# Three score buffers for self attention's first maxima, VectorE's weight splits moved, and cross attention's first step reordered

## The chip, the cores and the metric

The kernel runs on one core of a Trainium2 chip. A core has TensorE (PE, matmuls into PSUM, the accumulator memory), VectorE (DVE), ScalarE (ACT), GpSimd (POOL) and SyncE (SP), which issues nearly all of this kernel's DMA transfers. Each engine runs its own instructions in order and waits on semaphores that the others raise. The metric is the device time of one launch in microseconds (us); lower is better.

## The reference

One block of a diffusion transformer: self attention over 4 batches of 1024 rows of width 256, cross attention to 77 context rows of width 192, and a feed forward layer, each with a residual. Attention has 16 heads of 64, with rotary positions on queries and keys.

```python
def _attn(xq, ctx, wq, wkv, wo, bo):
    q = _heads(xq @ wq)
    k, v = jnp.split(ctx @ wkv, 2, axis=-1)
    k = _heads(k)
    v = _heads(v)
    ...
    q = _rope(q, sq, cq)
    k = _rope(k, sk, ck)
    sim = jnp.einsum('bhnd,bhmd->bhnm', q, k) * DH ** (-0.5)
    a = jax.nn.softmax(sim, axis=-1)
    o = jnp.einsum('bhnm,bhmd->bhnd', a, v)
    o = o.transpose(0, 2, 1, 3).reshape(xq.shape[0], xq.shape[1], MID)
    return o @ wo + bo
...
attn_in = _adaln(x, cond, ln1_w, ln1_b, g1_w, g1_b, b1_w, b1_b)
x = _attn(attn_in, attn_in, sa_wq, sa_wkv, sa_wo, sa_bo) + x
cross_in = _adaln(x, cond, ln1_w, ln1_b, g1_w, g1_b, b1_w, b1_b)
ctx_n = _ln(context, ca_lnc_w, ca_lnc_b)
x = _attn(cross_in, ctx_n, ca_wq, ca_wkv, ca_wo, ca_bo) + x
ffn_in = _adaln(x, cond, ln2_w, ln2_b, g2_w, g2_b, b2_w, b2_b)
h = jax.nn.gelu(ffn_in @ ff_w1 + ff_b1, approximate=False)
x = h @ ff_w2 + ff_b2 + x
```

`_adaln` is a layer norm whose scale and shift are computed from `cond` by two small products (the gate products). The inputs are float32.

## The kernel before

Three stages follow one another, each a block of its own with a barrier at its end: self attention, cross attention, feed forward. An engine's program is written out by hand, so the order of the code within an engine is the order in which it runs; only the semaphores tie engines together.

**Numbers in two parts.** Weights, normalised rows, queries and keys are used as a float16 high part and a float16 low part. ScalarE makes the high part by a copy (`weights_high`, `high`), VectorE or GpSimd the low part by a subtraction (`weights_low`, `low`), and a product is three float16 products (`split_product`).

**Self attention** works on one pair of heads of one batch at a time (32 such steps, index j or g). For each it projects keys (i = 0) and queries (i = 1) in halves (`project`, evacuated by `evacuate_kq` to `raw`), swaps neighbouring rows by two DMAs (`swap`), rotates on VectorE (`multiply`, `rotated`), splits (`high`, `low`), and keeps the difference of the two key halves in `kd` (`key_differences`). Then, for each of 8 tiles t of 128 queries, the row maximum of the scores is found in a trick of two products: `differences` (PE) puts the product with the key differences in PSUM, `rises` (ACT) takes its positive part, `bases` (PE) writes the product with the first key half to the same PSUM place, and `maxima` (DVE) adds the rise and takes the maximum, in two instructions, one for each head. For step 0 nothing else can be done meanwhile, and these first maxima alternate between two PSUM buffers, `ps_t` and `ps_s[1]` (`max_banks`, `rise_of`). The maxima are turned to a row by a transpose (`turn[1]` is half of `ps_t`), read by `row` (ACT), spread by a small DMA (`line`, SP) and subtracted from the scores by `shift`. From then on the steps overlap: maxima of step g+1 with scores, exponentials and values of step g.

**Before the first maxima** VectorE splits the key and query weights (units 0 to 3), computes the context's variances, rotates keys and queries of step 0, splits the value weights (units 4 and 5), and does the context's inverse roots. GpSimd makes the low parts of the first batch's normalised rows, then those of step 0's keys and queries (line 427), then the context's normalised rows `cs` (lines 430 and 435), whose transposes (`context_transposes`, into `ps_o`) TensorE does ahead of the last base product.

**At self attention's end** the last head pair is divided, split, and multiplied by `wo`; `residual` adds x, SP stores each of 8 tiles, and VectorE then makes the low parts of three pieces of cross attention's weights (`following_low` 5 to 7). Then comes the barrier (line 78).

**Cross attention** starts with the context's keys and values for all pairs, evacuated from the same six banks of `ps_s` and `ps_o`, with the projections of queries 0 to 2 between them into `ps_t`, and TensorE's gate products for the feed forward's norm (`ps_gate`, in `ps_o`), whose tables VectorE makes from `cond` (`tables`). Each of its 32 steps is then `bases`, `values` of the step before, the transpose of the maxima, `scores`, `totals`, `shift` and the projection of step g+3. One `reduce_max` over all 1232 scores of a row is `maxima(g)` here. `turned` is the rotation, `low` the low part.

## Time and profile before

| | us |
|---|---|
| three runs | 2147.86, 2151.58, 2152.63 |
| median of the runs | 2151.58 |
| profiled execution, its own time | 2151.02 |
| profiled execution, span | 2149.2 |
| busy PE, DVE, ACT, POOL | 2040.5, 1751.1, 1429.1, 18.1 |
| mean granted TensorE clock | 0.981 of full speed |

The profiled execution's own time is 1.8 us longer than its span. A row of a timeline has the start, the length of the merged instructions together (both us), the engine, the line of the kernel, the operation, the tile written <- the tiles read, their shapes and the count; in brackets stands how long the engine sat idle just before, and what released it. A row of windows has the stretch and its length, then for PE, PE's weight loads, DVE, ACT and POOL the busy us and the number of instructions, then the granted TensorE clock as a share of full speed (1.00 is 2.4 GHz, 0.50 is 1.2 GHz), the DMA engines' busy share and GB/s. SPq is SyncE's issuing of DMAs. Merged rows hide single ends: four instructions in a row of 2.02 us follow each other at about 0.5 us.

### The profile page before, as it was taken

How to read it: one execution, taken by the hardware profiler on the slowest of the kernel's cores; microseconds unless marked ns; L12 is line 12 of the kernel's file. 1: busy time of each engine (PE TensorE's matmuls, PEld its weight loads, DVE VectorE, ACT ScalarE, POOL GpSimd, SP SyncE). 2: the span in 40 equal slices, each digit the busy share in tenths (PEclk: the TensorE clock that was granted, in tenths of full speed). 3: DMA queues.
4: the chain of work that ended last, by engine and by line, in shares of the span. 5: the costliest groups of instructions: out<-in, count | busy, mean ns of one | idle time of the engine just before them, and what ended most of it. 6: DMA issues, size and time to landing. Idle time of an engine off the chain costs nothing. (4 is left out here: it accounts for less than half of the span.)

```text
span 2149.2 us, 43063 instructions
## 1 busy us (share of the span) xinstructions
PE 2040.5 (95%) x17544; PEld 934.3 (43%) x17544; DVE 1751.1 (81%) x2720; ACT 1429.1 (66%) x1844; POOL 18.1 (1%) x16
## 2 busy tenths in 40 slices
PE   4799999999999999999999999999988999979999
PEld 2233333345333334533333453333633455446676
DVE  6899899986999998699989779987588888754754
ACT  4588778774787777577787657786457666652452
POOL 3000000000000000000000000000000000000000
PEclk8899999999999999999999999999998999999999
DMA  6010111011111111111011012021332344333111
GB/s 204 30 40 31 60 40 41 31 60 41 61 41 40 51 41 41 41 60 60 31 41 41 31 51 80 31 56 35 102 113 91 106 145 141 105 101 109 40 40 40
DMA packets 100347, 136.62 MB, mean 64 GB/s; under 512 B 34533, under 2 KB 73399, under 8 KB 100151
## 3 DMA queue, kind: packets, MB, share of 16 engines
q1 hardware_dynamic: 100151, 133.88, 18.9%
q8 instruction: 139, 2.28, 0.4%
q14 instruction: 57, 0.47, 0.1%
HBM read 68.34 MB, written 13.11 MB: 38 GB/s over the span
## 5 line engine op out<-in xcount | busy, mean ns | idle before, releaser
L713 ACT ACTIVATE sa_probs<-sa_ps_s 128x1024 f32<-128x1024 f32 x512 | 496.1, 1022 | 130.9 <-PE sa_ps_s L490 130.8
L505 PE MATMUL sa_ps_o<-sa_probs,sa_v_pair 128*64 128x512 f32 x2048 | 531.0, 609 | 1.4 <-DVE sa_mx L895 1.4
L908 DVE TENSOR_TENSOR sa_acc<-sa_acc,sa_probs 128x1024 f32<-128x1024 f32 x384 | 452.7, 1220 | 19.8 <-ACT sa_probs L713 11.9
L895 DVE CUSTOM_DVE_ANT_0 sa_rise<-sa_ps_t,sa_rise 128x512 f32<-128x512 f32 x504 | 327.3, 687 | 121.8 <-PE sa_ps_t L467 121.6
L483 PE MATMUL sa_ps_s<-scores_or_weights 64*128 64x512 f16 x3072 | 374.8, 376 | 1.5 <-ACT raw_or_keys L687 1.5
L701 ACT ACTIVATE sa_rise<-sa_ps_t 128x1024 f32<-128x1024 f32 x252 | 257.4, 1021 | 140.8 <-PE sa_ps_t L460 139.4
L483 PEld LDWEIGHTS sa_ps_s<-scores_or_weights 64*128 64x128 f16 x3072 | 151.9, 94 | 156.1 <-ACT sa_v_pair L692 6.8
L505 PEld LDWEIGHTS sa_ps_o<-sa_probs,sa_v_pair 128*64 128x64 f32 x2048 | 115.8, 135 | 149.8 <-issue 126.8
L460 PE MATMUL sa_ps_t<-sa_kd,scores_or_weights 64*128 64x512 f16 x504 | 99.3, 389 | 19.3 <-ACT scores_or_weights L697 6.8
L460 PEld LDWEIGHTS sa_ps_t<-sa_kd,scores_or_weights 64*128 64x128 f16 x504 | 25.2, 93 | 201.1 <-issue 163.1
L467 PE MATMUL sa_ps_t<-scores_or_weights 64*128 64x512 f16 x504 | 98.1, 385 | 11.3 <-ACT sa_rise L701 11.2
L490 PE MATMUL sa_ps_s<-sa_m_line,sa_m_ones 32*128 32x512 f16 x1024 | 101.3, 385 | 0.0
L687 ACT ACTIVATE raw_or_keys<-sa_ps_t 128x512 f32<-128x512 f32 x118 | 71.1, 603 | 32.6 <-PE sa_ps_t L55 32.6
L908 DVE TENSOR_TENSOR sa_acc<-sa_probs 128x1024 f32<-128x1024 f32 x64 | 75.5, 1221 | 9.1 <-ACT sa_probs L713 6.4
L873 DVE TENSOR_TENSOR raw_or_keys<-raw_or_keys,ropeC 128x1024 f32<-128x1024 f32 x64 | 78.0, 1219 | 5.3 <-DMA sa_swp<-raw_or_keys 5.3
L55 PE MATMUL ca_ps_t<-xT_hi,scores_or_weights 128*64 128x512 f16 x512 | 80.6, 396 | 0.0
L2113 ACT ACTIVATE ff_hid<-ff_ps_h,ff_b_col 128x1024 f32<-128x1024 f32 x32 | 35.6, 1113 | 62.3 <-PE ff_ps_h L43 61.4
L878 DVE TENSOR_TENSOR raw_or_keys<-raw_or_keys,sa_swp 128x1024 f32<-128x1024 f32 x62 | 75.7, 1221 | 1.1
L874 DVE TENSOR_TENSOR sa_swp<-sa_swp,ropeS 128x1024 f32<-128x1024 f32 x62 | 75.5, 1218 | 0.0
L55 PE MATMUL ca_ps_t<-scores_or_weights,ca_o_hi 128*64 128x256 f16 x800 | 74.7, 284 | 0.0
L887 DVE TENSOR_TENSOR scores_or_weights<-raw_or_keys,scores_or_weights 128x1024 f16<-128x1024 f32 x62 | 73.8, 1191 | 0.4 <-ACT scores_or_weights L697 0.4
L697 ACT ACTIVATE scores_or_weights<-raw_or_keys 128x1024 f16<-128x1024 f32 x64 | 67.4, 1054 | 9.8 <-DVE raw_or_keys L878 9.8
(338 smaller groups left out, 3656.2 us busy)
## 6 DMA issues: line engine op xcount, KB each, us to landing
sa_swp<-raw_or_keys SPq DMA_DIRECT2D x124, 256.0 KB, 2.4
sa_inv<-sa_scratch SPq DMA_DIRECT2D x128, 128.0 KB, 2.9
ca_swp<-raw_or_keys SPq DMA_DIRECT2D x64, 256.0 KB, 2.4
ca_inv<-ca_scratch SPq DMA_DIRECT2D x64, 256.0 KB, 3.9
sa_xs<-in_x SPq DMA_DIRECT2D x4, 1024.0 KB, 5.7
sa_xr<-in_x SPq DMA_DIRECT2D x4, 1024.0 KB, 6.8
x_after_cross<-scores_or_weights SPq DMA_DIRECT2D x32, 128.0 KB, 2.2
ff_xr<-x_after_cross SPq DMA_DIRECT2D x4, 1024.0 KB, 6.3
```

Source lines behind the costliest of these rows:

```text
L55: ins = pe.matmul(out[part], lhs[a][lhs_at(k)][:, part], rhs[b][rhs_at(k)], start=(start and i == 0), stop=(stop and i == len(terms) - 1))
L460: ins = pe.matmul(max_banks(j, t)[:, half(x)], hi[rows(x), j % 3, 1, t * P:(t + 1) * P], kd[rows(x), j % 2, :], start=True, stop=True)
L467: ins = pe.matmul(max_banks(j, t)[:, half(x)], hi[rows(x), j % 3, 1, t * P:(t + 1) * P], hi[rows(x), j % 3, 0, 0:HALF], start=True, stop=True)
L483: pe.matmul(ps_s[c][:, half(x)], k[rows(x), s, 0, ks], q[rows(x), s, 1, half(c)], start=(n == 0), stop=False)
L490: ins = pe.matmul(ps_s[c][:, half(x)], m_ones[quarter, :], m_line[quarter, :], start=False, stop=True)
L505: ins = pe.matmul(ps_o[rows(x), half(c)], v_pair[:, kt, rows(x)], probs[:, kt % 2, c, half(x)], start=(kt == 0), stop=(kt == NK - 1))
L701: act.activation(rise_of(j, t), max_banks(j, t), ACT.Relu).then_inc(s_rise, 1)
L713: act.activation(probs[:, kt % 2, c, :], ps_s[c][:, :], ACT.Exp, scale=float(DH) ** -0.5).then_inc(s_p, 1)
L873: dve.tensor_tensor(raw[:, i, :], raw[:, i, :], ropeC[:, :], ALU.mult).then_inc(s_mul[i], 1)
L878: dve.tensor_tensor(raw[:, i, :], raw[:, i, :], swapped(j, i)[:, :], ALU.add).then_inc(s_rot[i], 1)
L895: dve.tensor_tensor_reduce(out=larger, in0=max_banks(j, t)[:, half(x)], in1=larger, scale=1.0, scalar=-3.0e38, op0=ALU.add, op1=ALU.max, a ...
L908: dve.tensor_tensor(acc[:, c, :], before, probs[:, kt % 2, c, :], ALU.add).then_inc(s_acc[c], 1)
```

## The change

It has five parts.

1. **First maxima.** A third PSUM buffer, `ps_o`, joins `ps_t` and `ps_s[1]`, with a third place for the rises; TensorE issues the differences of tile t+2 after the bases of tile t (before: t+1). Tile 2's wait for step 1's evacuated keys, which lie in `ps_o`. `context_transposes` come after the eighth base product. ScalarE evacuates step 1's keys both after rise 1, its queries after rises 3 and 4.
2. **VectorE's work before the first maxima.** The first value weight's low part and the context's roots move ahead of the rotation, the second one behind maximum 1. The low parts of step 0's keys and queries go from GpSimd to VectorE, ahead of the maxima. GpSimd's work on the context waits for the second base product. ScalarE makes the first key weight's high part between the norm's high parts, and the value weights' high parts between evacuations.
3. **SyncE** spreads the first row of maxima before it waits for the output bias's low part.
4. **Self attention's end.** `following_low` 5 to 7 come ahead of the residuals.
5. **Cross attention's first step.** TensorE does `bases(0)` ahead of the projection of step 2, and the gate products after step 0's projection of step 3. VectorE does `maxima(0)` ahead of `turned(1)`, and `tables` ahead of `maxima(1)`.

```diff
@@ self attention
         def max_banks(j, t):
-            return ps_s[1][:, :] if j == 0 and t % 2 else ps_t[:, :]
+            return (ps_t, ps_s[1], ps_o)[t % 3 if j == 0 else 0][:, :]
         def rise_of(j, t):
-            return probs[:, 0, 0, :] if j == 0 and t % 2 else rise[:, :]
+            return (rise[:, :], probs[:, 0, 0, :], probs[:, 0, 1, :])[t % 3 if j == 0 else 0]
...
             swap(1, 1)
+            line(0)
             sp.wait_ge(s_blo, 1)
             sp.dma_start(bo_rows[1:2, :], bo_low[1:2, :]).then_inc(s_brow, 16)
-            line(0)
...
-            for i in range(2):
-                pool.wait_ge(s_hi[i], 1)
-                pool.tensor_tensor(lo[:, 0, i, :], raw[:, i, :], hi[:, 0, i, :], ALU.subtract).then_inc(s_lo[i], 1)
+            pool.wait_ge(s_base, 2)
             pool.wait_ge(s_cst, 7)
...
                 bases(0, t)
-                if 1 <= t < TT - 1:
+                if t == 1:
+                    pe.wait_ge(s_kq_r[0], 4)
+                    differences(0, 2)
+                if 1 <= t < TT - 2:
                     maxima_free(0, t - 1, 2)
-                    differences(0, t + 1)
-                if t == TT - 2:
-                    pe.wait_ge(s_kq_r[0], 4)
-                    context_transposes()
+                    differences(0, t + 2)
+            maxima_free(0, 5, 2)
+            context_transposes()
...
@@ scalar
                 norm_high(0, n)
-            for n in range(4):
+                if n == 0:
+                    weights_high(0)
+            for n in range(1, 4):
                 weights_high(n)
-            for i in range(2):
-                for c in range(2):
-                    evacuate_kq(0, i, c)
+            evacuate_kq(0, 0, 0)
+            evacuate_kq(0, 0, 1)
+            weights_high(4)
+            evacuate_kq(0, 1, 0)
             act.wait_ge(s_cst, 3)
             act.activation(c_root[:], c_var[:], ACT.Sqrt).then_inc(s_croot, 1)
-            weights_high(4)
+            evacuate_kq(0, 1, 1)
             weights_high(5)
...
                 rises(0, t)
-                if 1 <= t < 5:
-                    evacuate_kq(1, (t - 1) // 2, (t - 1) % 2)
+                if t == 1:
+                    for c in range(2):
+                        evacuate_kq(1, 0, c)
+                if t in (3, 4):
+                    evacuate_kq(1, 1, t - 3)
...
@@ vector
             context_variances()
+            weights_low(4)
+            context_roots()
             dve.wait_ge(s_rope, 32)
...
-            weights_low(4)
-            weights_low(5)
-            context_roots()
+            for i in range(2):
+                low(0, i)
             for t in range(TT):
                 maxima(0, t)
+                if t == 1:
+                    weights_low(5)
...
+            for n in range(5, len(following)):
+                following_rest(n)
+                following_low(n)
             dve.wait_ge(s_x, 16 * B)
             for t in range(TT):
                 residual(B - 1, t)
-            for n in range(5, len(following)):
-                following_rest(n)
-                following_low(n)
...
@@ cross attention, tensor
-            for j in range(3):
+            for j in range(2):
...
             pe.wait_ge(s_cev, 4 * PAIRS // 2)
-            pe.wait_ge(s_par, 16 * 8)
...
+            pe.wait_ge(s_low, 1)
+            pe.wait_ge(s_hi, 1)
+            bases(0)
+            for c in range(2):
+                pe.wait_ge(s_q_r, 2 + c + 1)
+                project(2, c)
...
+                if g == 0:
+                    gate_products()
...
@@ vector
             low_keys(1)
+            maxima(0)
             turned(1)
             low(0)
             for g in range(G):
-                maxima(g)
+                if g == 1:
+                    tables()
+                if g >= 1:
+                    maxima(g)
...
-                if g == 0:
-                    tables()
```

`gate_products` is the loop of 16 products that stood in line, behind its wait for the eight parameter loads.

TensorE during the first maxima, before. Rows with `sa_kd` are differences, the others on the same tile are bases; `sa_ps_t` and `sa_ps_s1` are the buffers.

```order
L460 MATMUL sa_ps_t<-sa_kd,scores_or_weights 128x512 x2
L460 MATMUL sa_ps_s1<-sa_kd,scores_or_weights 128x512 x2
L467 MATMUL sa_ps_t<-scores_or_weights 128x512 x2
L467 MATMUL sa_ps_s1<-scores_or_weights 128x512 x2
L460 MATMUL sa_ps_t<-sa_kd,scores_or_weights 128x512 x2
L467 MATMUL sa_ps_t<-scores_or_weights 128x512 x2
L460 MATMUL sa_ps_s1<-sa_kd,scores_or_weights 128x512 x2
L467 MATMUL sa_ps_s1<-scores_or_weights 128x512 x2
```

And now:

```order
L458 MATMUL sa_ps_t<-sa_kd,scores_or_weights 128x512 x2
L458 MATMUL sa_ps_s1<-sa_kd,scores_or_weights 128x512 x2
L465 MATMUL sa_ps_t<-scores_or_weights 128x512 x2
L465 MATMUL sa_ps_s1<-scores_or_weights 128x512 x2
L458 MATMUL sa_ps_o<-sa_kd,scores_or_weights 128x512 x2
L458 MATMUL sa_ps_t<-sa_kd,scores_or_weights 128x512 x2
L465 MATMUL sa_ps_o<-scores_or_weights 128x512 x2
L458 MATMUL sa_ps_s1<-sa_kd,scores_or_weights 128x512 x2
L465 MATMUL sa_ps_t<-scores_or_weights 128x512 x2
L458 MATMUL sa_ps_o<-sa_kd,scores_or_weights 128x512 x2
```

The differences of a tile stood directly ahead of its own bases; now another tile's bases lie between them.

VectorE between step 0's rotated queries and the first maximum, before (`sa_c_...` are the context's roots, the instructions named ISA are the maxima):

```order
L878 TENSOR_TENSOR raw_or_keys<-raw_or_keys,sa_inv 128x1024
L986 SCALAR_TENSOR_TENSOR sa_wv_lo<-sa_staged,sa_wv_hi 128x1024 x2
L1003 RECIPROCAL sa_c_rstd<-sa_c_root 77x4
L1005 TENSOR_TENSOR sa_c_newton<-sa_c_rstd 77x4
L1007 SCALAR_TENSOR_TENSOR sa_c_newton<-sa_c_newton,sa_c_var 77x4
L1010 SCALAR_TENSOR_TENSOR sa_c_rstd<-sa_c_newton,sa_c_rstd 77x4
L895 ISA sa_rise,sa_mx<-sa_ps_t,sa_rise 128x512
```

And now (the pair on line 893 is `low(0, 0)` and `low(0, 1)`):

```order
L884 TENSOR_TENSOR raw_or_keys<-raw_or_keys,sa_inv 128x1024
L893 TENSOR_TENSOR scores_or_weights<-raw_or_keys,scores_or_weights 128x1024 x2
L901 ISA sa_rise,sa_mx<-sa_ps_t,sa_rise 128x512
L901 ISA sa_mx 128x1
L901 ISA sa_rise,sa_mx<-sa_ps_t,sa_rise 128x512
```

Two weight splits and four small instructions stood there; now two splits of the scores' operands.

TensorE at cross attention's first steps, before. The rows on `ca_gates` are the gate products, those on `k_hi,ca_hi` the bases, that on `ca_mx` the maxima's transpose.

```order
L55 MATMUL ca_ps_t<-xT_lo,scores_or_weights 64x512 x2
L1525 MATMUL ca_ps_o<-ca_condT,ca_gates 128x4 x8
L1456 MATMUL ca_ps_s<-k_hi,ca_hi 128x77 x16
L1540 MATMUL ca_ps_t<-ca_ident,ca_mx 16x128
L1466 MATMUL ca_ps_s<-ca_hi,k_hi 77x512 x2
```

Now the same bases follow the context's values directly (row on `context_or_sums`), and the gate products stand between the projection of step 3 and the bases of step 1:

```order
L43 MATMUL ca_ps_s<-scores_or_weights,context_or_sums 77x512 x24
L1474 MATMUL ca_ps_s<-k_hi,ca_hi 128x77 x16
L55 MATMUL ca_ps_t<-xT_hi,scores_or_weights 64x512 x4
...
L55 MATMUL ca_ps_t<-xT_lo,scores_or_weights 64x512 x2
L1450 MATMUL ca_ps_o<-ca_condT,ca_gates 128x4 x8
L1474 MATMUL ca_ps_s<-k_hi,ca_hi 128x77 x16
L1505 MATMUL ca_ps_o<-ca_probs,v_all 64x512 x4
L1556 MATMUL ca_ps_t<-ca_ident,ca_mx 16x128
```

The 16 gate products moved from ahead of the first bases to ahead of the second.

## Rows read from the trace of the kernel before

**Rows 1.** The page, busy time of each engine.

```profile
PE 2040.5 (95%) x17544; PEld 934.3 (43%) x17544; DVE 1751.1 (81%) x2720; ACT 1429.1 (66%) x1844; POOL 18.1 (1%) x16
```

**Rows 2.** Windows: the first maxima, and what follows them to 100 us.

```profile
42.00:62.00 20.00, 9.66 (x40) 2.34 (x40) 14.62 (x35) 11.09 (x13) 10.66 (x7) 0.50 0.32 113
...
62.00:100.00 38.00, 27.42 (x205) 11.88 (x205) 32.66 (x49) 22.40 (x28) 0.00 (x0) 0.84 0.07 29
```

**Rows 3.** Timeline of TensorE (PE), first maxima: start us, us, instruction, idle before.

```profile
44.31 0.61 PE L460 MATMUL sa_ps_t<-sa_kd,scores_or_weights 64*128 64x512 f16 x2 [6.81 <-ACT scores_or_weights L697]
...
52.89 0.61 PE L467 MATMUL sa_ps_s<-scores_or_weights 64*128 64x512 f16 x2 [1.12 <-ACT sa_probs L701]
...
55.04 0.61 PE L467 MATMUL sa_ps_t<-scores_or_weights 64*128 64x512 f16 x2 [1.12 <-ACT sa_rise L701]
```

**Rows 4.** Timeline of ScalarE (ACT), one rise of the first maxima.

```profile
53.97 1.02 ACT L701 ACTIVATE sa_rise<-sa_ps_t 128x1024 f32<-128x1024 f32 x1 [0.64 <-PE sa_ps_t L460]
```

**Rows 5.** Timeline of VectorE (DVE), from the rope products to the last first maximum.

```profile
33.28 1.23 DVE L873 TENSOR_TENSOR raw_or_keys<-raw_or_keys,ropeC 128x1024 f32<-128x1024 f32 x1 [5.29 <-DMA sa_swp<-raw_or_keys]
...
38.67 3.14 DVE L874 TENSOR_TENSOR sa_inv<-sa_inv,ropeS 128x1024 f32<-128x1024 f32 x1
...
42.99 2.35 DVE L986 SCALAR_TENSOR_TENSOR sa_wv_lo<-sa_staged,sa_wv_hi 128x1024 f16<-128x1024 f32 x2
...
47.65 0.68 DVE L895 CUSTOM_DVE_ANT_0 sa_rise<-sa_ps_t,sa_rise 128x512 f32<-128x512 f32 x1
...
48.26 0.68 DVE L895 CUSTOM_DVE_ANT_0 sa_rise<-sa_ps_t,sa_rise 128x512 f32<-128x512 f32 x1
...
63.41 1.22 DVE L873 TENSOR_TENSOR raw_or_keys<-raw_or_keys,ropeC 128x1024 f32<-128x1024 f32 x1
```

**Rows 6.** Timeline of GpSimd (POOL), the first 60 us.

```profile
18.46 3.38 POOL L423 TENSOR_TENSOR xT_lo<-sa_staged,xT_hi 128x512 f16<-128x512 f32 x3 [0.72 <-ACT xT_hi L757]
...
38.06 2.67 POOL L427 TENSOR_TENSOR scores_or_weights<-raw_or_keys,scores_or_weights 128x1024 f16<-128x1024 f32 x1 [16.22 <-ACT scores_or_weights L697]
...
47.83 3.97 POOL L430 TENSOR_SCALAR sa_cs<-sa_cs,sa_c_mv,sa_c_rstd 77x192 f32<-77x192 f32 x4 [0.50 <-DVE sa_c_rstd L1010]
...
51.89 3.69 POOL L435 TENSOR_TENSOR sa_cs<-sa_cs,sa_crow 77x768 f32<-77x768 f32 x2
```

**Rows 7.** Timeline of VectorE (DVE), the key weights' low parts.

```profile
21.07 2.99 DVE L986 SCALAR_TENSOR_TENSOR sa_wk_lo<-sa_staged,sa_wk_hi 128x1024 f16<-128x1024 f32 x2 [1.64 <-ACT sa_wk_hi L761]
```

**Rows 8.** Timeline of VectorE and ScalarE, end of self attention.

```profile
1533.37 1.42 DVE L928 SCALAR_TENSOR_TENSOR sa_xr<-sa_ps_s,sa_xr 128x256 f32<-128x256 f32 x4 [4.33 <-PE sa_ps_s L55]
...
1537.16 2.35 DVE L1029 SCALAR_TENSOR_TENSOR scores_or_weights<-sa_xs,scores_or_weights 128x1024 f16<-128x1024 f32 x2
...
1529.16 1.99 ACT L772 ACTIVATE scores_or_weights<-sa_xs 128x1024 f16<-128x1024 f32 x2
```

**Rows 9.** Waits of the DMA queue (SPq), end of self attention: us, times, longest.

```profile
SPq L78 <- DMA x_after_self<-sa_xr: 1.2, 1, 1.2
```

**Rows 10.** Timeline of TensorE, start of cross attention.

```profile
1570.31 1.92 PE L1525 MATMUL ca_ps_o<-ca_condT,ca_gates 128*128 128x4 f32 x16 [2.78 <-DMA ca_cols<-in_L_xcond_b_b]
...
1574.15 0.38 PE L1540 MATMUL ca_ps_t<-ca_ident,ca_mx 128*16 128x128 f32 x1 [1.54 <-DVE ca_mx L1779]
...
1577.17 0.65 PE L1473 MATMUL ca_ps_s<-ca_m_line,ca_m_ones 32*77 32x512 f16 x4
...
1592.36 0.28 PE L1540 MATMUL ca_ps_t<-ca_ident,ca_mx 128*16 128x128 f32 x1 [0.81 <-DVE ca_mx L1779]
```

**Rows 11.** Timeline of VectorE, ScalarE and SyncE (SPq), start of cross attention.

```profile
1565.95 1.23 DVE L1767 TENSOR_TENSOR raw_or_keys<-raw_or_keys,ropeC 128x1024 f32<-128x1024 f32 x1 [1.71 <-DMA ca_swp<-raw_or_keys]
...
1563.88 2.02 ACT L1645 ACTIVATE v_all<-ca_ps_s 77x512 f32<-77x512 f32 x4
...
1570.79 1.08 ACT L1603 ACTIVATE raw_or_keys<-ca_ps_t 128x512 f32<-128x512 f32 x2
...
1574.86 0.63 SPq L1319 DMA_DIRECT2D ca_m_line<-ca_m_rows  x1
```

21 lines of the change are left out of this document (11 added, 10 removed).

## The prediction

> **What bounds the kernel now.** I read the page first: TensorE is busy for 95% of the span [rows 1], so a gain must come from a stretch in which it waits. The change touches three: the start up to about 100 us, self attention's end, and cross attention's start. The windows show the first as the largest loss: from 42 to 62 us TensorE is busy 9.66 of 20 us, and at a granted clock of 0.50, that is 1.2 GHz [rows 2]. Then I took the timelines of each engine there. TensorE's bases start every 2.15 us (52.89, 55.04), each after 1.12 us of idle that a rise on ScalarE ends [rows 3]. A rise takes 1.02 us and itself waited 0.64 us for the differences [rows 4]. So the period is a serial loop over two engines: bases, differences, rise, next bases. VectorE needs only 2 x 0.61 = 1.22 us a tile (47.65 to 48.26 for one of two) [rows 5], and the two buffers are not what holds it: it is that the differences of a tile are issued behind the bases of the one before.
>
> **Part 1 and 2, the first maxima.** *Start.* The product with rope's sines took 3.14 us from 38.67; operations of its kind and size take 1.22 to 1.23 [rows 11] (1565.95: 1.23). It ended at 41.81, 1.08 us after GpSimd's low part of 2.67 us from 38.06 ended (40.73) [rows 5, 6]. With that work on VectorE the product takes 1.22 us: the rotation ends 1.93 us earlier, and the first differences start at 44.31 - 1.93 = 42.38 [rows 3]. VectorE then does the two low parts (2.4 us, to 43.5) in the time in which ScalarE makes a high part and a rise. Before, VectorE came to the first maximum at 47.65, held by 2.35 us of value weights from 42.99 and the roots behind them [rows 5]. These go into two holes: one split (1.2 us) and the roots (0.73 us without their stall) lie between 31.2 and 33.1 us, ahead of a wait for the swap that ends at 33.28, after 5.29 us of idle [rows 5]; the other behind maximum 1. The cover of the first is thin; without it the cost is some 0.2 us.
>
> *Pace.* I follow each tile with these durations: rise 0.65 us after the differences start, bases at the rise's end, maximum 0.64 us later if VectorE is free. Maximum 0 starts at 44.75, 1 at 45.97 (VectorE bound). The differences of tile 2 wait for both evacuations of step 1's keys (2 x 0.5 us behind rise 1), to 46.02; rise 2 ends at 47.7, its bases are ready at 48.4. In this hole VectorE does the second split. From there differences are always ahead, the loop has three buffers, and its pace is VectorE's 1.22 us: six tiles from 48.4 to 48.9 end at 55.8 to 56.2. GpSimd, released at 45.6 by the second bases, may hold the split up once: its four operations last 3.97 us together [rows 6], so up to 1.0, on average 0.5 us. I take the later end, 56.1; before, VectorE was done at 63.41 [rows 5]: **-7.3 us**. The ends are -7.7 (no hold-up) and -6.5 (a full hold-up and 0.2 from the first hole, 0.1 a tile of latency).
>
> The context's transposes need GpSimd's six operations, 7.75 us from the first to the last end before (47.83 to 55.58) [rows 6]; from 45.6 that is 53.4, with one split between them 54.5, and the last maximum's transpose is due at 56.2: hidden, with 0.4 us to spare behind 1.3 us of transposes.
>
> *What follows* up to the next differences is one chain on VectorE from its row at 63.41 (rotation of step 1), whose swaps are issued by 51 us: it moves as a whole. **Part 3** frees the row's DMA from a wait behind the bias's low part; TensorE's shift waited for it by 0.1 to 0.2 us: **-0.1 us**.
>
> *Key weights.* ScalarE now makes the first high part 3.6 us earlier, behind the first of the norm. Before, VectorE idled 1.64 us for it, and its two low parts took 2.99 us from 21.07 [rows 7], while GpSimd's three ran to 21.84 [rows 6]: the first took 1.8 us instead of 1.15. Now VectorE can ask at 19.4, but the two engines' operations seem to exclude each other as at 38.67, and TensorE needs both the fourth norm part and the second weight part. From 19.6 there are two operations of 1.12 us left on GpSimd and two of 1.15 on VectorE in whatever order: 19.6 + 4.5 = 24.1, before 24.06. **0 us**; were they free of each other, up to -1.2.
> The Trainium skill says the same in "SBUF — State Buffer", section "Who interferes with whom": a VectorE instruction with two SBUF inputs contends with a GpSimd instruction that reads SBUF, and the later one is blocked for the whole of the other. By that rule this edit gives 0, against 1.2 us by ScalarE's times alone; the row at 38.67, blocked until 40.73, agrees with it.
>
> **Part 4, self attention's end.** The three low parts now start when ScalarE's high parts allow (first row of two from 29.16 ends at 31.15 [rows 8]; the three end at about 1532.8), and the first residual waited for TensorE until 1533.37 after 4.33 us of idle: they fit with 0.5 us to spare. VectorE then ends with the eight residuals near 1536.1 (four take 1.42) instead of 1537.16 + 2.35 = 1539.51. But the barrier also waits for the last store: SyncE's own wait for it took 1.2 us after the last issue [rows 9], to about 1538.9. So of the 3.4 us only about **-0.55 us** come out; bounds 0 and -0.9.
>
> **Part 5, cross attention's first step** (times on the old clock). The gate products waited for their parameters until 1570.31, and took 1.92 us; bases(0) stood behind them, and the maxima's transpose came at 1574.15 [rows 10]. Now bases(0) start when ScalarE has evacuated the last values, 1563.88 + 2.02 = 1565.90 [rows 11], and maxima(0) end at 1567.9. But VectorE did `turned(1)` at 1565.95 [rows 11]; it now begins 1.9 us later, takes 3.6 us, and `low(0)` behind it ends at 1572.6. ScalarE's evacuation of projection 2 waits for that low part (it was at 1570.79, two in 1.08 us [rows 11]): it ends at 1573.75. The transpose needs its bank and comes at 1573.8, a gain of 0.35. That is lost again on SyncE: swap(2) waits for the same evacuation, its two issues take 1.1 us, and the row's DMA stands behind them: 1574.95 instead of 1574.86 [rows 11], and its packets behind 512 KB. The shift, at 1577.17 before, comes 0.1 to 0.5 later: +0.2. From the shift TensorE does not idle until 1592, when it waited 0.81 us for maxima(2) [rows 10]. Into this unbroken stretch the gate products are put: +1.92, of which the 0.81 is absorbed. Sum +0.2 + 1.92 - 0.81 = **+1.3 us**. Bounds: the gate's 1.92 twice as long in the half clock and no slack, +4.0; the shift 1.5 us earlier and the slack used, -0.4.
>
> **Sum.** -7.3 - 0.1 + 0 - 0.55 + 1.3 = -6.65 us. Against the profiled execution's 2151.02 us that is 2144.4; it is 0.56 us below the median of the runs shown (2151.58), so I say **2144.6 us**. Its own range, from the ends of the terms, is 2142.4 to 2147.0.
>
> **Rivals.**
> A. *The first cross step gains.* If the shift's chain were freed and gate products and bases(0) (1.92 + 0.4) fell out of it, part 5 gives -1.9: total -9.85, 2141.2. For it: before, both stood in line ahead of maxima(0). Against: the evacuation behind `turned(1)` and TensorE's unbroken work after the shift.
> B. *GpSimd and VectorE are free of each other at 19 us.* TensorE starts 1.2 us earlier and all with it: total -7.85 - 0.4, 2142.8. Against: the row at 38.67.
> C. *The pace stays.* If ScalarE's rises stay the loop, only the 1.93 us of the start come out: -1.93 - 0.1 - 0.55 + 1.3 = -1.3, 2149.7. Against: nothing but order joins a rise to the last bases. Nearly the same time results if GpSimd's operations each wait for one of VectorE's (six times 1.1 more): the transposes then end near 61.3, -1.6 in total, 2149.4.
> D. *Slower: TensorE's clock.* Over 42 to 62 us it was at 1.2 GHz; from 62 to 100 its mean was 0.84, with 27.42 us busy [rows 2]. If with the new idle pattern it stayed at 0.50 there, the work takes 27.42 x 0.84/0.50 = 46.1, 18.6 more; the 10.6 us of idle hide at most that: +8.0 and in total +1.4, 2152.4. It decides from the point where over 6.65 us are lost, some 17 us of work at the lower level beyond the old. Against: the stretch after the first maxima keeps its order.
>
> **How the numbers follow.** Forecast 0.58, A 0.12, B 0.13, C and its like 0.13, D 0.04. The range 2141.0 to 2149.5 holds the forecast, B, most of A and half of C. A measurement here tells 0.2%, 4.3 us, from no change. Beyond it lie A, B and nine tenths of the forecast: faster 0.76; within it the rest, C and part of D: 0.21; slower 0.03.
>
> **What would show it.** Right: the differences start near 42.4; the maxima's starts lie 1.22 us apart from tile 2 on; the maxima's transpose at 56.1; TensorE's first projection still at 24.2; in cross attention `turned(1)` right behind `maxima(0)`, shift to shift no gain, gate products without idle on both sides. Wrong: a pace over 1.5 us a tile, TensorE waiting for the context's rows, a shift in cross attention that comes over 1 us earlier relative to the barrier, or a clock of 0.50 beyond 85 us.

## The result and the profile after

The changed kernel takes 2142.40 us (median of six runs, 2137.29 to 2143.38) against 2151.48 us for the kernel before beside it (six runs, 2147.86 to 2153.32): a ratio of 0.996, 95% interval 0.9949 to 0.9971. That is 9.1 us less, 6 to 11 by the interval. The profiled execution took 2141.59 us with a span of 2139.5 (before 2151.02 and 2149.2), 9.4 us less. The prediction said 2144.6 us, from terms that add up to 6.65 us less; the time lies inside its range, 2.2 us below its value, and nearer to rival A's 2141.2. The traces show below that it is not rival A's mechanism that brought it there.

The page's busy times, and two windows that answer to [rows 2]. The first ends 8 us earlier than its fellow, since the first maxima do, and the second follows it:

```profile
PE 2036.9 (95%) x17544; PEld 933.9 (44%) x17544; DVE 1750.6 (82%) x2722; ACT 1428.3 (67%) x1844; POOL 14.9 (1%) x14
...
40.00:54.00 14.00, 8.59 (x32) 1.64 (x32) 12.74 (x31) 10.79 (x13) 8.17 (x6) 0.50 0.59 203
54.00:92.00 38.00, 28.02 (x211) 12.85 (x211) 32.70 (x49) 22.40 (x28) 0.00 (x0) 0.87 0.07 29
```

TensorE now works for 61% of the first window instead of 48%, and VectorE for 91% of it: VectorE has become the engine that bounds the first maxima. The clock behind them is no lower than before (0.87 against 0.84), so rival D fell.

TensorE during the first maxima (columns as in [rows 3]). `sa_kd` marks differences:

```profile
41.94 0.61 PE L458 MATMUL sa_ps_t<-sa_kd,scores_or_weights 64*128 64x512 f16 x2 [4.81 <-ACT scores_or_weights L697]
...
45.56 0.61 PE L458 MATMUL sa_ps_o<-sa_kd,scores_or_weights 64*128 64x512 f16 x2 [0.37 <-ACT raw_or_keys L687]
...
47.29 0.61 PE L465 MATMUL sa_ps_o<-scores_or_weights 64*128 64x512 f16 x2 [0.69 <-ACT sa_probs L701]
...
49.30 0.61 PE L458 MATMUL sa_ps_o<-sa_kd,scores_or_weights 64*128 64x512 f16 x2 [0.49 <-DVE sa_mx L901]
...
55.49 0.38 PE L582 MATMUL sa_ps_t<-sa_ident,sa_mx 128*16 128x128 f32 x1 [0.18 <-DVE sa_mx L901]
```

Where the bases waited 1.12 us for each rise [rows 3], the waits now end by VectorE's maxima (`sa_mx`): a buffer comes free, the rises are ahead. The transpose, due at 56.1 in the prediction, is at 55.49. VectorE in the same stretch, answering to [rows 5]:

```profile
32.83 1.23 DVE L879 TENSOR_TENSOR raw_or_keys<-raw_or_keys,ropeC 128x1024 f32<-128x1024 f32 x1 [0.26 <-DMA sa_swp<-raw_or_keys]
...
38.23 1.22 DVE L880 TENSOR_TENSOR sa_inv<-sa_inv,ropeS 128x1024 f32<-128x1024 f32 x1
...
44.32 0.69 DVE L901 CUSTOM_DVE_ANT_0 sa_rise<-sa_ps_t,sa_rise 128x512 f32<-128x512 f32 x1 [1.26 <-PE sa_ps_t L465]
...
46.77 1.22 DVE L992 SCALAR_TENSOR_TENSOR sa_wv_lo<-sa_staged,sa_wv_hi 128x1024 f16<-128x1024 f32 x1
47.94 0.69 DVE L901 CUSTOM_DVE_ANT_0 sa_probs<-sa_ps_o,sa_probs 128x512 f32<-128x512 f32 x1
...
49.17 0.69 DVE L901 CUSTOM_DVE_ANT_0 sa_rise<-sa_ps_t,sa_rise 128x512 f32<-128x512 f32 x1
...
55.36 1.22 DVE L879 TENSOR_TENSOR raw_or_keys<-raw_or_keys,ropeC 128x1024 f32<-128x1024 f32 x1
```

The sine product takes 1.22 us (3.14 before). The stall of 5.29 us ahead of the rope product has shrunk to 0.26: the moved split and the roots fill it. From 47.94 a tile starts every 1.23 us, and the maxima end at 55.36 against 63.41. GpSimd, answering to [rows 6], with the norm's three low parts and the first of the context's operations:

```profile
18.30 5.34 POOL L423 TENSOR_TENSOR xT_lo<-sa_staged,xT_hi 128x512 f16<-128x512 f32 x3 [0.73 <-ACT xT_hi L757]
...
46.29 1.00 POOL L428 TENSOR_SCALAR sa_cs<-sa_cs,sa_c_mv,sa_c_rstd 77x192 f32<-77x192 f32 x1
47.28 1.58 POOL L428 TENSOR_SCALAR sa_cs<-sa_cs,sa_c_mv,sa_c_rstd 77x192 f32<-77x192 f32 x1
```

Self attention's end, VectorE and TensorE, answering to [rows 8]:

```profile
1523.78 2.35 DVE L1035 SCALAR_TENSOR_TENSOR scores_or_weights<-sa_xs,scores_or_weights 128x1024 f16<-128x1024 f32 x2
1526.05 1.41 DVE L934 SCALAR_TENSOR_TENSOR sa_xr<-sa_ps_s,sa_xr 128x256 f32<-128x256 f32 x4
...
1532.11 4.65 PE L43 MATMUL ca_ps_s<-context_or_sums,raw_or_keys 128*128 128x308 f16 x24 [4.46 <-PEq L78]
```

In this execution the residuals start straight behind the splits, without a wait for TensorE: the splits held them. TensorE idles 4.46 us over the barrier where it idled 4.29. TensorE at cross attention's start, answering to [rows 10]: the first transpose of the maxima, the first shift, the gate products, and the fourth transpose. Below it stands the same work as a window of 30 us, first of the kernel before and then of after:

```profile
1564.98 0.27 PE L1556 MATMUL ca_ps_t<-ca_ident,ca_mx 128*16 128x128 f32 x1 [4.75 <-ACT raw_or_keys L1621]
...
1567.97 0.65 PE L1491 MATMUL ca_ps_s<-ca_m_line,ca_m_ones 32*77 32x512 f16 x4 [0.30 <-DMA ca_m_line<-ca_m_rows]
...
1571.43 1.95 PE L1450 MATMUL ca_ps_o<-ca_condT,ca_gates 128*128 128x4 f32 x16
...
1591.43 0.28 PE L1556 MATMUL ca_ps_t<-ca_ident,ca_mx 128*16 128x128 f32 x1
```

```profile
1566.00:1596.00 30.00, 24.87 (x217) 10.65 (x213) 23.14 (x26) 14.36 (x23) 0.00 (x0) 0.89 0.35 107
```

```profile
1557.00:1587.00 30.00, 24.88 (x225) 11.06 (x227) 22.86 (x25) 14.11 (x23) 0.00 (x0) 0.94 0.33 107
```

TensorE waits 4.75 us for the evacuation of projection 2, the shift comes no earlier relative to the work ahead of it, and the gate products stand in unbroken work: all three as predicted. The mean granted clock of the stretch is not: 0.94 against 0.89.

**Where the 9.7 us of the span come from**, read from the two traces as the distance of the same instruction: 0.46 at the first projection, 2.4 at the first differences, 8.06 at the first maxima's transpose, 7.9 at the transpose of every later step of self attention. It is 7.3 at the first residual, 7.7 at the barrier, 9.05 at the end of the context's values, where no instruction was changed, 9.2 at the shift, 8.9 at the fourth transpose, 10.0 at the tenth. So the stretch from the barrier on gave 2 us net, and it had to be found out whether they belong to the change.

### The profile page after: what moved, and what is told of

It reads as the page before. It is cut to its first block and busy times, and to the rows that moved or that the text cites. A ratio compares the mean times of both kernels' runs of the same rounds, so it can differ in the third digit from the quotient of the medians.

```text
span 2139.5 us, 43064 instructions
## 1 busy us (share of the span) xinstructions
PE 2036.9 (95%) x17544; PEld 933.9 (44%) x17544; DVE 1750.6 (82%) x2722; ACT 1428.3 (67%) x1844; POOL 14.9 (1%) x14
```

## The experiments

Each was timed beside the kernel before on the same chip, and ratios are to that. The anchors: P is TensorE's first projection, D its first differences, M the end of the first maxima on VectorE, R the first residual, B TensorE's first product of cross attention, V the end of the context's values, S the first shift and T4 the fourth transpose of cross attention.

**1. The start alone.** Parts 1 to 3 of the change, and nothing of parts 4 and 5.

```diff
-            for n in range(5, len(following)):
-                following_rest(n)
-                following_low(n)
             dve.wait_ge(s_x, 16 * B)
             ...
+            for n in range(5, len(following)):
+                following_rest(n)
+                following_low(n)
```

(and cross attention as before)

> Only the start of self attention is changed (three score buffers, the order of VectorE, GpSimd and ScalarE there, the earlier line DMA); self attention's end and cross attention are as before. Theory S (the whole loss of time is at the start): the distance at the anchors settles at 7.9 us, as in the trace of the changed kernel from 80 us on, and the time is 7.9 us below the kernel before, about 2143.6; the 9.1 us of the whole change then need another 1.2 from elsewhere. Theory K (the granted clock gives the rest): the distance up to the barrier at self attention's end is 7.9 us, and what the total differs from that by goes with the mean granted clock of each run and not with the edit. Rival A (cross attention's first step gains about 1.9 us): this kernel stays 1 to 2 us slower than the whole change. The prediction's own terms give -7.4 us, 2144.1.

Measured: 2142.78 against 2149.33 us, ratio 0.9969 (0.9957 to 0.9981), 6.7 us less, 4.1 to 9.2. D to M is 13.4 us, as in the changed kernel. The start carries most of the gain. Whether the rest is real these times can't say, since their interval holds 8 us as well as 6. The expectation of 7.9 us at the anchors missed in this pair: at M the distance to the kernel before is 9.02 us, at R 6.77. From M to R, where hardly an instruction was moved, the fourteen traces of this document take 1470.0 to 1472.8 us, so a distance to one trace of another kernel carries an uncertainty of more than 2 us by the end of self attention.

**2. Cross attention alone.** Part 5 of the change on the kernel before.

```diff
+            maxima(0)
             turned(1)
             low(0)
             ...
-            ins.then_inc(s_gate, 1)
+            bases(0)
             ...
+                if g == 0:
+                    gate_products()
```

> Only cross attention's first step is reordered. The prediction's term: +1.3 us, about 2152.8. From the trace of the changed kernel with the clock's part taken out: +1.95 for the gate products, -0.88 of slack at maxima(2) used, -0.15 at the shift, so +0.9 us, about 2152.4. Rival A: -1.9 us, 2149.6. In the trace: the maxima's transpose between 0.3 us later and 0.3 us earlier relative to the last product of the context's values; the gate products directly behind the projection of step 3.

```profile
1574.41 0.37 PE L1547 MATMUL ca_ps_t<-ca_ident,ca_mx 128*16 128x128 f32 x1 [4.75 <-ACT raw_or_keys L1612]
...
1580.99 1.95 PE L1441 MATMUL ca_ps_o<-ca_condT,ca_gates 128*128 128x4 f32 x16
...
1593.06 0.28 PE L1547 MATMUL ca_ps_t<-ca_ident,ca_mx 128*16 128x128 f32 x1
```

Measured: ratio 1.0000 (0.9990 to 1.0011), which excludes neither +1.3 nor -1.9 us. From the shift (1577.42) to the second transpose (1585.12) it took 7.70 us, 6.38 in the kernel before: 1.3 us more for 1.95 us of gate products. But the granted clock of the two stretches is not the same, 0.92 here and 0.82 there, and the section on the prediction takes this up. From there to the fourth transpose (1600.99) 15.87, before 16.75.

**3. Self attention's end alone.** Part 4 on the kernel before, the diff of experiment 1 the other way round.

> Only self attention's end is changed: the three low parts of cross attention's weights ahead of the residuals. The prediction's term: -0.55 us (bounds 0 and -0.9). Theory from the trace of the changed kernel: the three low parts end 0.6 us after TensorE's first output is ready, so the first residual and all stores come 0.6 us later, and what VectorE's earlier end gives back leaves +0.2 us at the barrier. In the trace: first residual at about 1533.97 instead of 1533.37, TensorE's first product of cross attention at 1540.03 instead of 1539.84; the total +0.2, which the times alone cannot tell.

VectorE, then TensorE's first product behind the barrier:

```profile
1531.56 2.35 DVE L1029 SCALAR_TENSOR_TENSOR scores_or_weights<-sa_xs,scores_or_weights 128x1024 f16<-128x1024 f32 x2
1534.03 1.42 DVE L928 SCALAR_TENSOR_TENSOR sa_xr<-sa_ps_s,sa_xr 128x256 f32<-128x256 f32 x4
...
1540.10 5.99 PE L43 MATMUL ca_ps_s<-context_or_sums,raw_or_keys 128*128 128x308 f16 x24 [3.89 <-PEq L78]
```

Measured: ratio 1.0003 (0.9994 to 1.0011). The expectation missed: the splits end at 1533.9, just as TensorE's output is ready, and TensorE idles 3.89 us over the barrier instead of 4.29. From residual to barrier it is 6.07 us, before 6.47. So part 4 gives 0.40 us where the splits fit, and what I had read from the changed kernel's trace, that they never do, does not hold: of the seven traces with all three splits ahead, only that one and experiment 8's have residuals that follow the splits without a wait, with TensorE idle for 4.46 and 4.22 us.

**4. The changed kernel again.**

> The changed kernel once more, beside the three others. Theory K: its times spread over some 5 us and go with the mean granted clock of each run (0.001 of the mean clock is 4.3 us at half clock, so up to 2.1 us of work lost), and a second trace has the same distances at the anchors (-7.9 up to self attention's end, +0.2 at the barrier) but other lengths of the half-clock episodes in cross attention, where the first trace gained 1.3, 0.7 and 1.1 us. Rival: the same episodes come again with the same lengths, since they depend on the kernel's own idle times; then they belong to the change.

VectorE and TensorE at self attention's end:

```profile
1526.37 1.42 DVE L934 SCALAR_TENSOR_TENSOR sa_xr<-sa_ps_s,sa_xr 128x256 f32<-128x256 f32 x4 [0.26 <-PE sa_ps_s L55]
...
1532.45 4.80 PE L43 MATMUL ca_ps_s<-context_or_sums,raw_or_keys 128*128 128x308 f16 x24 [3.90 <-PEq L78]
```

Measured: 2140.39 us, ratio 0.9958 (0.9945 to 0.9971). The same program, and this time VectorE waits 0.26 us for TensorE and the barrier costs 3.90. D is at 40.91 (41.94 in the first trace), for a reason that the last section shows. From B to V it takes 23.80 us, 23.65 in the first trace: the short length came again, as the expectation's rival had it. The twelve timed runs of this kernel go with the mean granted clock of each: those at 0.986 and 0.987 took 2137.29 to 2141.59 us, those at 0.982 and 0.983 took 2143.23 to 2143.92. So a spread of 6 us in one and the same program goes with the clock.

**5. Two buffers again,** with VectorE's and GpSimd's moves kept.

```diff
-            return (ps_t, ps_s[1], ps_o)[t % 3 if j == 0 else 0][:, :]
+            return ps_s[1][:, :] if j == 0 and t % 2 else ps_t[:, :]
             ...
-                    differences(0, t + 2)
+                    differences(0, t + 1)
```

> The changed kernel, but self attention's first maxima use two buffers again and the differences of tile t+1 stand behind the bases of tile t, as before; all moves of VectorE, ScalarE and GpSimd stay. Theory S (the pace is set by the order and the buffers): the first two maxima start at the changed kernel's places, and from tile 2 on they come every 2.15 us: six tiles from about 6.4 us behind the first differences, the end about 18.4 us behind them where the changed kernel needs 13.4; so 5 us slower than the changed kernel, about -4 us against the kernel before. Rival P (VectorE's moves alone give most of it, since VectorE was late with the first maximum): the end 15 us or less behind the first differences, within 1.5 us of the changed kernel.

TensorE:

```profile
49.34 0.61 PE L465 MATMUL sa_ps_s<-scores_or_weights 64*128 64x512 f16 x2 [1.12 <-ACT sa_probs L699]
...
51.49 0.61 PE L465 MATMUL sa_ps_t<-scores_or_weights 64*128 64x512 f16 x2 [1.12 <-ACT sa_rise L699]
...
60.00 0.38 PE L580 MATMUL sa_ps_t<-sa_ident,sa_mx 128*16 128x128 f32 x1 [1.41 <-DVE sa_mx L899]
```

The period of 2.15 us and its 1.12 us of idle are back, to the hundredth. M is 18.16 us behind D (18.4 expected, 13.42 in the changed kernel). Measured: 2147.96 us, ratio 0.9980 (0.9970 to 0.9991); 4.3 us less than before, 4 expected.

**6. Three buffers only,** the other half: the new order on TensorE and ScalarE's evacuations, nothing moved on VectorE or GpSimd.

```diff
+            return (ps_t, ps_s[1], ps_o)[t % 3 if j == 0 else 0][:, :]
             ...
+                    differences(0, t + 2)
```

> The kernel before with the three score buffers, the new order of differences and bases, and ScalarE's order of evacuations that they need; VectorE, GpSimd and the rest are as before, so VectorE comes to the first maximum 3.3 us behind the first differences. Theory S: eight tiles at 1.22 us from there, the last maximum ends 13.2 us behind the first differences instead of 19.1 (before), so -5.9 us, about 2 us slower than the changed kernel. Rival C (ScalarE's rises keep the pace): over 1.5 us a tile, the end over 15.5 us behind the first differences, a gain of under 3.6 us.

VectorE:

```profile
47.21 0.68 DVE L900 CUSTOM_DVE_ANT_0 sa_rise<-sa_ps_t,sa_rise 128x512 f32<-128x512 f32 x1
...
54.99 0.69 DVE L900 CUSTOM_DVE_ANT_0 sa_rise<-sa_ps_t,sa_rise 128x512 f32<-128x512 f32 x1
...
57.43 1.22 DVE L878 TENSOR_TENSOR raw_or_keys<-raw_or_keys,ropeC 128x1024 f32<-128x1024 f32 x1
```

D at 43.87, M at 57.43: 13.56 us, a pace of 1.28 a tile, where 19.10 had been. Measured: ratio 0.9964 (0.9950 to 0.9978), 7.7 us less, 4.7 to 10.8, where 5.9 were expected. Rival C is dead: the order and the third buffer, changed together, are worth 5.5 us at M; with them the moves add 1.9 of the sine product and 0.1 here; without them, as experiment 5 shows, 1.9 and 0.9.

**7. The key weights' high part late again.**

```diff
-                if n == 0:
-                    weights_high(0)
-            for n in range(1, 4):
+            for n in range(4):
                 weights_high(n)
```

> The changed kernel, but ScalarE makes the first key weight's high part behind all four of the norm again. The prediction's term for this edit was 0 (up to -1.2). From the traces (first projection at 23.75, 23.78 and 23.83 with it, 24.21, 24.11 and 24.08 without it) it is worth 0.35 us: TensorE's first projection here at 24.1, everything behind it 0.35 us later than in the changed kernel; GpSimd's three low parts take 3.38 us again instead of 5.34. The times can't tell this from nothing.

GpSimd:

```profile
18.42 3.38 POOL L423 TENSOR_TENSOR xT_lo<-sa_staged,xT_hi 128x512 f16<-128x512 f32 x3 [0.73 <-ACT xT_hi L757]
```

GpSimd's three low parts take 3.38 us again instead of 5.34, and P is at 24.16, as in the five traces without the edit (24.08 to 24.21); the eight with it have 23.75 to 24.05. So the edit gives 0.3 us. Measured: ratio 0.9964 (0.9952 to 0.9977), which tells nothing of such a size.

The same trace bears on cross attention, which it leaves as in the changed kernel. Windows from the shift to the second transpose, in the kernel before, in the changed kernel and here:

```profile
1577.17:1583.55 6.38, 6.38 (x55) 2.45 (x53) 4.06 (x8) 4.55 (x6) 0.00 (x0) 0.82 0.07 27
```

```profile
1567.97:1575.57 7.60, 7.60 (x69) 4.13 (x69) 5.51 (x9) 4.55 (x6) 0.00 (x0) 0.94 0.18 72
```

```profile
1569.70:1578.04 8.34, 8.34 (x71) 4.38 (x69) 5.50 (x9) 4.66 (x6) 0.00 (x0) 0.85 0.16 63
```

The order of the work is that of the changed kernel, and the length differs from it by 0.74 us with the granted clock, 0.85 against 0.94.

**8. low(0) ahead of turned(1)** in cross attention, on the changed kernel: an attempt at a better one.

```diff
             maxima(0)
-            turned(1)
             low(0)
+            turned(1)
             ...
-            high(1)
             for c in range(2):
                 evacuate_q(2, c)
             ...
                 row(g)
+                if g == 0:
+                    high(1)
             ...
+                if g == 0:
+                    line(0)
                 if g + 2 < G:
                     swap(g + 2)
```

> The changed kernel, but in cross attention VectorE does low(0) ahead of turned(1), ScalarE evacuates projection 2 and the first row ahead of high(1), and SyncE spreads the first row ahead of the swap of step 2. Theory W (TensorE waits there only because the evacuation of projection 2 stands behind turned(1) and low(0)): the 4.75 us that TensorE waited for it shrink to about 1.1, the maxima's transpose comes 6 us instead of 9.2 us behind the last product of the context's values, the shift 3.3 us earlier, and the kernel is 3 us faster than the changed one, about 2139. Rival V (the chain of the swap of step 2 and VectorE binds): TensorE waits later for step 2's queries or its maxima, and of the 3.3 us at most 1 is left at the fourth transpose. Rival K: the clock is at half for longer, since TensorE has less work before the shift, and takes 1 to 2 us back.

TensorE, then the same 30 us as a window:

```profile
1561.56 0.27 PE L1559 MATMUL ca_ps_t<-ca_ident,ca_mx 128*16 128x128 f32 x1 [1.23 <-ACT raw_or_keys L1624]
...
1564.97 0.41 PE L1494 MATMUL ca_ps_s<-ca_m_line,ca_m_ones 32*77 32x512 f16 x4 [1.72 <-DMA ca_m_line<-ca_m_rows]
...
1581.27 0.28 PE L1559 MATMUL ca_ps_t<-ca_ident,ca_mx 128*16 128x128 f32 x1 [0.83 <-DVE ca_mx L1801]
```

```profile
1557.00:1587.00 30.00, 25.85 (x247) 11.76 (x249) 24.84 (x28) 16.49 (x25) 0.00 (x0) 1.00 0.40 120
```

The wait is 1.23 us instead of 4.75, S comes 9.10 us behind V (12.21 in the changed kernel), and, against rival K, the clock stays at 2.4 GHz through the stretch. Of the 3.1 us 2.3 are left at T4, behind a new wait of 0.83 for the third maxima. Measured: 2140.74 us, ratio 0.9951 (0.9933 to 0.9968), against 0.996 and 0.9958 of the changed kernel: in the right direction, and not told apart.

**9. The gate products in TensorE's wait,** on the changed kernel.

```diff
+            gate_products()
             pe.wait_ge(s_low, 2)
             ...
-                if g == 0:
-                    gate_products()
```

> The changed kernel, but TensorE does the gate products in the 4.75 us in which it waits ahead of the first maxima's transpose of cross attention, not behind the projection of step 3. Theory G (their 1.95 us lie in TensorE's unbroken stretch, 0.9 of it used by slack): the transpose and the shift stay where they are, the second transpose comes 1.7 us earlier, and at the fourth about 1.0 us is left, since TensorE then waits 0.9 us for the third maxima; so 1 us faster than the changed kernel. Rival D (the gate's parameters arrive too late): the gate products end after 1565 on the changed kernel's clock, and the shift is later by as much. Rival K: the length of the half-clock episode behind the wait changes by 3 us and hides the difference.

TensorE:

```profile
1563.83 2.31 PE L1450 MATMUL ca_ps_o<-ca_condT,ca_gates 128*128 128x4 f32 x16 [0.92 <-DMA ca_cols<-in_L_xcond_b_b]
...
1585.02 0.28 PE L1557 MATMUL ca_ps_t<-ca_ident,ca_mx 128*16 128x128 f32 x1 [0.41 <-DVE ca_mx L1796]
```

The parameters are there in time, S stays (12.23 us behind V), the second transpose comes 1.65 us earlier than in the changed kernel, T4 1.2. At the 27th transpose nothing is left (287.75 us behind V; 287.81). Measured: ratio 0.9951 (0.9937 to 0.9965).

**10. Two splits ahead of the residuals, one behind,** on the changed kernel.

```diff
-            for n in range(5, len(following)):
+            for n in (5, 6):
             ...
                 residual(B - 1, t)
+            following_rest(7)
+            following_low(7)
```

> The changed kernel, but at self attention's end only two of the three low parts stand ahead of the residuals, the third behind them. Theory R (three splits end 0.6 us too late): the first residual comes 0.6 us earlier relative to the steps before it, the last store too, and TensorE's first product of cross attention 0.6 us earlier. Rival: VectorE's end, now 1.2 us later against the residuals, sets the barrier and takes it back (it would end 1.5 us ahead of the last store's landing). The times can't tell 0.6 us; the trace can.

VectorE and TensorE:

```profile
1525.80 1.42 DVE L934 SCALAR_TENSOR_TENSOR sa_xr<-sa_ps_s,sa_xr 128x256 f32<-128x256 f32 x4 [1.41 <-PE sa_ps_s L55]
...
1531.86 5.01 PE L43 MATMUL ca_ps_s<-context_or_sums,raw_or_keys 128*128 128x308 f16 x24 [3.88 <-PEq L78]
```

VectorE now has 1.41 us to spare, and the barrier costs 3.88 us, which the changed kernel reaches too where its splits fit (3.90 in experiment 4). It only takes out the execution in which they don't. Measured: ratio 0.9942 (0.9926 to 0.9958).

**11. All together:** experiments 8 and 10, the gate products between the first scores and the first shift, the tables ahead of `turned(2)`.

```diff
+                if g == 0:
+                    gate_products()
                 pe.wait_ge(s_line, 16 * (g + 1))
                 shift()
             ...
+                if g == 0:
+                    tables()
                 if g + 2 < G:
                     turned(g + 2)
```

> The changed kernel with low(0) ahead of turned(1) as in the run above, one low part behind the residuals at self attention's end, the gate products between the first scores and the first shift of cross attention (where TensorE waited 1.72 us for the row's DMA), and the tables ahead of turned(2), so that the values of step 0 don't wait for them. Expected against the changed kernel: -0.6 at self attention's end, -3.1 at the shift plus up to 0.3 for the gate, -1.95 behind it less 0.5 to 1.5 that TensorE then waits for maxima that the swap of step 3 holds: in all -3 to -4.5 us, about 2137 to 2138. Rival V (VectorE's chain binds at once): no more than the run with low(0) first gave.

TensorE:

```profile
1565.48 1.95 PE L1455 MATMUL ca_ps_o<-ca_condT,ca_gates 128*128 128x4 f32 x16
...
1574.15 0.28 PE L1561 MATMUL ca_ps_t<-ca_ident,ca_mx 128*16 128x128 f32 x1 [1.40 <-DVE ca_mx L1803]
```

S is 9.2 us and T4 31.84 us behind V (12.2 and 35.67 in the changed kernel's first trace), so 3.8 us are won in cross attention's first steps, of which 2.5 are left at the 27th transpose (285.26 us behind V). There it proves little: two of the five traces with the old order of cross attention have 285.5 and 285.6 at the same place, the other three 288.7 to 289.8. Measured: 2139.82 us, ratio 0.9941 (0.9929 to 0.9954), the lowest median of the changed kernels; its interval still overlaps that of the changed kernel. That it is the better one is shown for cross attention's first steps only.

**12. The kernel before again.** After experiment 4 it was open whether the 1.3 us between B and V belong to the change.

> The kernel before once more, for a second trace of it. It gives what the same kernel varies by at the anchors. Theory S: first differences to the end of the first maxima 19.10 us, second evacuation's swap to the first differences 14.1 us, barrier 6.47 us behind the first residual, first shift of cross attention 12.3 us behind the end of the context's values, fourth transpose at 34.9 to 37.7 us behind it. Open: from the barrier to the end of the context's values the four traces with the old order of cross attention took 25.0 to 25.2 us and seven of nine with the new order 23.6 to 24.0 (two 25.0), with the same instructions in that stretch. If that is chance, a short one (under 24.1) can come here too; if it belongs to the new order, this one takes 25.0 to 25.2 again.

```profile
1540.52 6.06 PE L43 MATMUL ca_ps_s<-context_or_sums,raw_or_keys 128*128 128x308 f16 x24 [4.29 <-PEq L78]
```

The 24 products take 6.06 us, as in the first trace, where 4.65 and 4.80 were read in the changed kernel. B to V is 25.06. Measured: 1.0002 (0.9992 to 1.0011), the kernel against itself. D to M is 19.12 and R to B 6.47, both as before; S comes 12.69 us behind V instead of 12.35, T4 34.92 instead of 35.48.

## Why the prediction was right, and where it missed

**Part 1 and 2, the start: right, and 0.3 us too small.** The start term held: from the swap's issue to the first differences it is 14.1 us in four traces with the old order of VectorE's work (14.4 in experiment 12), 12.2 to 12.3 in the traces with the new one, 1.9 less (1.93 said). From D to M the prediction had 13.7 us and the traces 13.42, against 19.10. The 0.3 is the hold-up that I had put in at 0.5: the split at 46.77 took its 1.22 us although a GpSimd operation was running (46.29 to 47.29). Experiments 5 and 6 show each half to do what was claimed. That the rises' length did not set the loop is shown: rival C fell, though the rises still take their 1.02 us. Not shown is the prediction's aside that the two buffers were not what held it. Order and third buffer were only changed together, and with two buffers the differences of tile t+2 would have to wait for the maxima of tile t.

**Key weights: 0 said, 0.3 measured** (experiment 7). The mechanism was right. The two engines alternate, 5.34 us for GpSimd's three instead of 3.38. The term was off because I let the alternation begin at 19.6, while VectorE's first split began at 19.19; GpSimd's last low part, which TensorE waits for, ended at 23.64. Rival B would have put P near 23.0; none of the eight traces comes under 23.75.

**Part 3, the line: 0.1 said, 0 to 0.2 measured.** In the profiled pair it gave nothing. Transpose to shift is 13.4 us in both traces: SyncE issues the line at 56.21 instead of 74.62, but the scores stand ahead of the shift until then in both. In the second trace of the kernel before and in experiment 3, where the scores were done earlier, TensorE waited 0.23 and 0.19 us for this line, and no trace with part 3 has such a wait.

**Part 4: 0.55 said, 0.40 measured where the splits fit,** as a slack of 0.5 us was foreseen; in the profiled execution they didn't, and it cost 0.17. The term was mis-sized by leaving out how much that slack moves from run to run, from none to 0.55 us.

**Part 5: +1.3 said, about +1.0 at the same clock, +0.1 as the traces came.** The step that failed is the shift: +0.2 said, and it comes about 0.15 earlier, 12.2 us behind V in six traces, 12.3 in four of five with the old order (12.7 in one). The prediction let the swap of step 2 hold the row's DMA back on SyncE; from the first transpose to the shift it is 3.0 us with either order, though the shift now waits 0.30 us for that DMA.

The gate products cost what was said (1.95 us, 1.92 said), but it takes the clock to see it. In six traces with the new order the stretch from shift to second transpose takes 7.6 to 8.3 us, mean 7.8, in five with the old one 6.25 to 6.5, mean 6.4: 1.4 us more. Multiplied by its granted clock, which gives its length at 2.4 GHz, the stretch is 5.2 to 5.3 us in all five and 7.1 in all six, 1.9 more. The missing 0.5 us is clock: it is 0.80 to 0.84 in the five and 0.90 to 0.94 in five of the six. The sixth is experiment 7 with 0.85, and there the stretch takes 8.34 us, 1.9 more than the old mean.

From the second to the fourth transpose it is 15.9 us in all six, and 16.0 to 18.9 in the old five, mean 17.0. The 18.9, experiment 1, holds 1.6 us of clock: its last step takes 9.57 us at 0.82, 7.93 at 1.00 in the other four. What the gate products absorb is TensorE's wait for the third maxima, and it was 0.81, 0.05, 0.28, 1.10 and 1.32 us in the old five, mean 0.7, where the prediction took the first. So at the same clock part 5 costs -0.15 + 1.9 - 0.7, about +1.0 us. As the traces came, T4 is 0.1 us later behind V on average. Rival A, -1.9, did not come either way.

**The sum.** From the runs: -7.9 for the start (0.3 of it the key weights), -0.4 for the end, +1.0 for cross attention: -7.3 us, where -6.65 was said. The measured -9.1 (6 to 11) and -8.9 hold it. The profiled pair has 9.4. Of the 2.1 us between, 1.3 lie between B and V and 0.7 between shift and second transpose, both by the granted clock; other stretches with the same instructions differ by as much and cancel here. So in the profiled pair the clock, and not rival A, took the time below the forecast, and whether the change has a part in that is open.

**The piece from B to V.** All five traces with the old order took 25.0 to 25.2 us; of the nine with the new one seven took 23.6 to 24.0 and two 25.0. The instructions and their order are the same (a trace can lack a few records, hence 146 and 144), and TensorE is busy throughout. The windows of before and after tell what does:

```profile
1539.84:1564.82 24.98, 24.98 (x146) 13.82 (x148) 16.29 (x21) 12.31 (x22) 0.00 (x0) 0.89 0.37 130
```

```profile
1532.11:1555.76 23.65, 23.65 (x144) 13.18 (x144) 16.29 (x21) 12.17 (x22) 0.00 (x0) 0.94 0.38 137
```

The granted clock is 0.88 or 0.89 in the seven long ones and 0.93 or 0.94 in the seven short ones, and length times clock is 22.2 to 22.3 us in all fourteen. So the difference is how long the granted clock stays at 1.2 GHz behind the barrier.

**What stays open** is whether the change brings the clock back earlier there. Chance would divide the fourteen traces like this about once in a hundred, but two traces with the new order are long, neither part 4 nor the barrier's length goes with it (experiment 2 has the old end and a short one), and no experiment moved the clock by itself. It also decides the half us of part 5: five of the six traces compared there are short ones, and experiment 7 is a long one. If it belongs to the change, it is worth up to 1 us here and 0.5 us behind the shift.

## What to carry to other kernels

Where a loop runs over two engines with two buffers, write down its period from one row of each engine before asking for faster instructions: here 2.15 us was bases, differences and rise in a row, and the third buffer with the next tile's differences issued earlier brought it to the 1.22 us of the engine that had idled. Sum such a change by anchors that several traces share, since whole times of one kernel differ by 6 us and more than half of the edits here are under 1. And where TensorE is busy throughout, multiply a stretch's length by its granted clock before comparing it between traces: here that turned 1.4 us for 1.95 us of moved products back into 1.9, and explained a difference of 1.3 us between stretches with the same instructions.

## What the runs showed of the hardware

GpSimd and VectorE did not exclude each other in every pairing. In the kernel before, a VectorE product with both inputs in SBUF waited until GpSimd's subtraction of two SBUF tiles had ended [rows 5, 6]. In the changed kernel a VectorE split with two SBUF inputs started at 46.77, in the middle of a GpSimd operation with one large SBUF input and per-row scalars (46.29 to 47.29), and took 1.22 us, no longer than alone; GpSimd's next operation took 1.58 us instead of 1.00. The split took 1.22 us in all nine traces in which it stands there. The Trainium skill says in "SBUF — State Buffer", section "Who interferes with whom", that a VectorE instruction with two SBUF inputs contends with a GpSimd instruction that reads SBUF, and that the shared ports are locked for one of the two at a time. If GpSimd's operation holds them to the end of its row, VectorE should have waited 0.5 us; the trace shows only GpSimd held up, and the measurement decides here. In which part of its row that operation reads SBUF no trace shows.

Slow stretches of TensorE move between executions of one program, and the granted clock does not always show the first of them. Two products of the changed kernel's first projection:

```profile
28.84 0.67 PE L55 MATMUL sa_ps_s<-xT_hi,sa_wq_hi 128*64 128x512 f16 x2
...
29.61 0.40 PE L55 MATMUL sa_ps_s<-xT_lo,sa_wq_hi 128*64 128x512 f16 x2
```

A pair takes 0.67 us up to 29.3 and 0.40 from 29.6 on. In the second trace of the same kernel the short durations begin at 26.8, and D comes 1.03 us earlier by it. The same happens in the kernels with the old start: D is at 42.90, 43.49, 44.03 and 44.31 in the traces of experiments 3, 12 and 2 and of the kernel before, with the same instructions up to there. In the first two traces of the changed kernel, the first of the kernel before and experiments 3 and 12 the windows give 1.00 as granted clock for all of this; in experiments 2, 7 and 9, with the same long durations, they give 0.50 from 26 to 29 us. So a difference of 1 us at the start of a single trace is no finding, and product durations tell more than the clock column there.
